# A graph network's MLP: first half interleaved with the edge stage, second half with transposed wide rows

### Which function is being tuned?

```python
# layer 2
neigh_mean = segment_sum(x[src], dst, n) / deg[:, None]
h = layer_norm(x @ W_self.T + neigh_mean @ W_neigh.T + bias) * gamma + beta
x = layer_norm(x + h)
# layer 3
msg = relu(x[src] + edge_attr @ W_edge + b_edge)
aggr = segment_sum(msg, dst, N)
h = (1.0 + eps) * x + aggr
h = gelu(layer_norm(h @ W1 + b1, g1, be1))     # 512 -> 1024
h = gelu(layer_norm(h @ W2 + b2, g2, be2))     # 1024 -> 512
h = layer_norm(x + h, gA, bA)
m = gelu(h @ M1) @ M2                          # 512 -> 1024 -> 512
x = layer_norm(x + layer_norm(h + m, gB, bB))
```

### What does the change do?

Layer 2 aggregates all ten tiles first, and transposes and multiplies them after that. The adjacency matrix is then free, and the first half's MLP weights are loaded and split in its place while the linear products run.

The edge stage is unrolled: one step for each edge tile, 160 of them, and 56 more. Each engine's step does its part of an edge tile and then a piece of the first MLP half, given by the distance `o` between the step and the one that closed the node window. The embedding is two tiles ahead, on three PSUM banks, where it was three ahead on four. The branch for unsorted edges is taken before the stage. The ten vectors of the MLP are loaded at the end of layer 2.

```diff
-AHEAD = 3
+AHEAD = 2
+GROUPS = ((0, 4), (4, 7), (7, 10))
...
+def closing(n):
+
+    return EPW * (n + 1) + MARGIN - 1 if n < NT - 1 else ET - 1
...
+        MLP_END = closing(NT - 1) + 56
+        EMBED, WINDOW, ROW, WIDE, DOWN = 0, 3, 5, 6, 7
```

SyncE, around the end of layer 2:

```diff
+            sp.wait_ge(aggregated, A_L2 + NT)
             sp.dma_start(w_edge_raw[:, 1], w_edge).then_inc(w_edge_loaded, 16)
+            for i in range(4):
+                raw = (up1_raw, down1_raw)[i // 2]
+                sp.dma_start(raw[:, i % 2 * KT:(i % 2 + 1) * KT], w3[:, i * KT:(i + 1) * KT]).then_inc(mlp_w_loaded[i % 4], 16)
...
             sp.wait_ge(x3_stored, 16 * NT)
+            sp.wait_ge(first_linear_done, R_L2 + NT)
+            for i in range(3):
+                sp.dma_start(bias_gamma_beta1[:, i], v1[i].partition_broadcast(P)).then_inc(mlp_vectors_loaded, 16)
+            for i in range(5):
+                sp.dma_start(vectors2[:, i], v2[i].partition_broadcast(P)).then_inc(mlp_vectors_loaded, 16)
+            for i in range(2):
+                sp.dma_start(gamma_beta_b[:, i], v2[5 + i].partition_broadcast(P)).then_inc(mlp_vectors_loaded, 16)
```

VectorE (`v.wait_ge(mlp_vectors_loaded, 160)` stands ahead of its first edge tile):

```diff
+            def mlp1(t):
+                for n in range(NT):
+                    o = t - closing(n)
+                    if o == 7:
+                        h0t_lo(n)
+                    if o == 13:
+                        y1_bias(n, 0)
+                    if o == 17:
+                        y1_bias(n, 1)
+                        y1_variance(n)
+                    if o == 20:
+                        y1_times_gamma(n)
+                    if o == 21:
+                        y1_norm(n)
...
+                    if o == 54:
+                        h4(n)
...
+                for t in range(MLP_END):
+                    if t < ET:
+                        edge(t)
+                    elif t == ET:
+                        message_lo(ET - 1)
+                    mlp1(t)
```

TensorE, layer 2 and the steps of the edge stage:

```diff
+            l2_transpose(0)
+            l2_transpose(1)
+            for n in range(NT):
+                l2_linear(n)
+                if n + 2 < NT:
+                    l2_transpose(n + 2)
...
+            def mlp1(t):
+                for n in range(NT):
+                    o = t - closing(n)
+                    if o == 4:
+                        h0_transpose(n)
+                    if 8 <= o < 16:
+                        up1_part(n, (o - 8) // KT, (o - 8) % KT)
+                    if o == 23:
+                        y1_transpose(n, 0)
+                    if o == 26:
+                        y1_transpose(n, 1)
+                    if 32 <= o < 40:
+                        down1_part(n, o - 32)
+                if 0 <= t - ET - 4 < 4:
+                    h4_transpose(t - ET - 4)
+                f, late = divmod(t - ET - 26, 2)
+                if 0 <= f < 8 and not late:
+                    up2_part(0, f)
...
+                for t in range(AHEAD):
+                    embed(t)
+                for t in range(MLP_END):
+                    if t + AHEAD < ET:
+                        embed(t + AHEAD)
+                    if t < ET:
+                        scatter(t)
+                    mlp1(t)
```

```diff
+            def up2_part(group, f):
+                i, w = 8 * group + f, width(group)
...
+                c = slice(f % 4 * P, (f % 4 + 1) * P)
+                for k in range(KT):
+                    q = f // 4 * KT + k
+                    nc.tensor.matmul(psum_bank[i % 3][:, 0:w], up2_hi[:, q, c], h4t[group][:, 0, k, 0:w], start=k == 0, stop=False)
+                    nc.tensor.matmul(psum_bank[i % 3][:, 0:w], up2_lo[:, q, c], h4t[group][:, 0, k, 0:w], start=False, stop=False)
+                    last = nc.tensor.matmul(psum_bank[i % 3][:, 0:w], up2_hi[:, q, c], h4t[group][:, 1, k, 0:w], start=False, stop=k == KT - 1)
+                last.then_inc(m_done, 1)
...
+            for n in range(*GROUPS[1]):
+                h4_transpose(n)
+            for f in range(8):
+                up2_part(1, f)
+            for n in range(*GROUPS[2]):
+                h4_transpose(n)
+            for n in range(*GROUPS[0]):
+                down2(n, 0)
+            for f in range(8):
+                up2_part(2, f)
+            for group in (1, 2):
+                for n in range(*GROUPS[group]):
+                    down2(n, group)
```

On ScalarE the transposed rows of groups 1 and 2 wait for the first half's last row:

```diff
+            def h4_upper(n, group):
...
+                if group == 1:
+                    a.wait_ge(h4_ready, NT)
+                if group == 2:
+                    a.wait_ge(m_done, 8)
```

More of the change, by code:

```diff
@@ L74, in whole, with splits @@
     return r % 4 == 1
-def splits(j, r):
-    return 2 * EPW * 3 // 4 * j + (sum(not whole(i) for i in range(r + 1)) if r >= -1 else -1)
+def splits(t):
+    return sum(not whole(i) for i in range(t + 1))
 def need(eng, sem, value, since=0):
@@ L355, in build @@
         x3_stored = sem("x3_stored")
-        w3_loaded = sem("w3_loaded")
-        w3_last_ready = sem("w3_last_ready")
+        mlp_w_loaded = [sem(f"mlp_w_loaded_{i}") for i in range(4)]
+        mlp_w_hi = sem("mlp_w_hi")
+        mlp_w_ready = sem("mlp_w_ready")
         edge_attr_arrived = [sem(f"edge_attr_loaded_{i}") for i in range(2)]
@@ L704, in _, with gather @@
-            with g.Else():
-                g.nop()
-            g.nop()
+            def gather(t):
+                need(g, edge_z_ready, t - 7)
+                at_ = t % 16
+                if t % 4 == 0:
+                    g.sem_inc(fence, 1)
+                    g.tensor_copy(gather_index[:, at_:at_ + 4], src_index[:, t:t + 4]).then_inc(gather_index_ready, 1)
+                    need(g, gather_index_ready, t // 4 + 1)
+                g.sem_inc(fence, 1)
+                g.indirect_dma_start(gathered(t), None, x3_table[:, :],
+                                     bass.IndirectOffsetOnAxis(ap=gather_index[:, at_:at_ + 1], axis=0)).then_inc(
+                                         rows_gathered[t % 8], 16)
+                if t % 4 == 3 and t >= 4:
+                    attr_lo(t // 4)
@@ L716, in h0 @@
                 need(g, x3_scaled, n + 1)
[L717 to L723 removed]
+                need(g, edge_window_copied, n + 1)
@@ new lines, in _ @@
+            general = g.value_load(flag[0:1, 0:1], min_val=0, max_val=ET * P)
+            with g.If(general > ET * P - N_EDGES):
+                with g.Fori(0, NT) as d:
+                    with g.Fori(0, ET) as t:
+                        g.wait_ge(message_summed, d * ET + t)
+                        g.sem_inc(fence, 1)
+                        g.tensor_copy(gather_index[:, 0:1], src_index[:, bass.ds(t, 1)]).then_inc(gather_index_ready, 1)
+                        g.wait_ge(gather_index_ready, d * ET + t + 1)
+                        g.sem_inc(fence, 1)
+                        g.indirect_dma_start(gathered_rows[:, 0], None, x3_table[:, :],
+                                             bass.IndirectOffsetOnAxis(ap=gather_index[:, 0:1], axis=0)).then_inc(rows_gathered[0], 16)
+                for t in range(MLP_END):
+                    mlp1(t)
+                g.nop()
@@ L750, in _ @@
+            with g.Else():
+                attr_lo(0)
+                for t in range(MLP_END + 8):
+                    if t < ET:
+                        gather(t)
+                    mlp1(t - 8)
+                g.nop()
+            g.nop()
+            for n in range(NT):
+                rstd(NT + n, n % 2, N_MLP)
+                rstd_outer(NT + n, n % 2, O_MLP)
         @block.scalar
@@ new lines, in _ @@
+            for n in range(NT):
+                b = n % 2
+                need(a, node_rows_transposed, n + 1, T_L2)
+                if n >= 2:
+                    need(a, first_linear_done, n - 1, R_L2)
+                nc.scalar.copy(x_agg_split2[:, b, 0, 0], psum_bank[6 * b])
+                nc.scalar.copy(x_agg_split2[:, b, 1, 0], psum_bank[6 * b + 1]).then_inc(rows_hi, 1)
+                if n == 2:
+                    a.wait_ge(w_edge_loaded, 16)
+                    nc.scalar.copy(w_edge_split[:, 0], w_edge_raw[:, 1]).then_inc(weights_hi, 1)
+                if n >= 3:
+                    mlp_hi(2 * n - 6)
+                    mlp_hi(2 * n - 5)
@@ new lines, in mlp1 @@
+            def mlp1(t, by_windows=True):
+                for n in range(NT):
+                    o = t - closing(n)
+                    if o == -4:
+                        scaled_x3(n)
+                    if o == 1 and by_windows:
+                        window_copy(n)
+                    if o == 6:
+                        h0t_hi(n)
+                    if o == 22:
+                        gelu1(n)
+                    if o == 24:
+                        y1t_upper(n, 0)
+                    if o == 27:
+                        y1t_upper(n, 1)
+                    if o == 46:
+                        gelu2(n)
+                if 0 <= t - ET - 6 < 4:
+                    h4_upper(t - ET - 6, 0)
+                if 0 <= t - ET - 16 < 8:
+                    mlp_hi(16 + t - ET - 16)
+                f, late = divmod(t - ET - 27, 2)
```

(168 more changed lines are left out.)

922 lines of the change are left out of this document (399 added, 523 removed).

### What did one profiled run look like?

The page is one execution under the profiler, slowest core; times in us unless marked ns, Lnnn a source line. Parts: engine busy times, 40 slices in busy tenths (PEclk is TensorE's granted clock), DMA queues, the critical chain, the costliest instruction groups (busy, mean ns, idle before and its releaser), DMA issues.

```text
span 1685.4 us, 21260 instructions
## 1 busy us (share of the span) xinstructions
PE 1553.4 (92%) x6952; PEld 1197.1 (71%) x6952; DVE 999.2 (59%) x1720; ACT 455.0 (27%) x715; POOL 421.0 (25%) x566
## 2 busy tenths in 40 slices
PE   8999999999999999999999899578887887999995
PEld 4447888788788787887878688445555555878884
DVE  8976653423334325223354746589999994798554
ACT  1013021212223123113232311034444443232220
POOL 0000100001011010012100212377777772342111
PEclk9999989999999999999999999799999998999997
DMA  2000021212313212125431101266666654110111
GB/s 92 1 2 6 26 87 51 75 50 83 116 50 110 89 50 100 50 109 219 171 119 57 44 19 50 88 205 213 201 209 199 213 163 131 32 32 26 44 38 44
DMA packets 51933, 154.36 MB, mean 92 GB/s; under 512 B 7840, under 2 KB 8096, under 8 KB 49184
## 3 DMA queue, kind: packets, MB, share of 16 engines
q1 hardware_dynamic: 32672, 90.63, 15.7%
q0 software_dynamic: 19200, 62.93, 11.3%
HBM read 122.07 MB, written 31.46 MB: 91 GB/s over the span
## 4 chain that ended last, share of the span: by engine, by line
PE 74%; DVE 9%; issue 5%; DMA 4%; POOL 4%; ACT 2%; DVEq 0%; SPq 0%; POOLq 0%; ACTq 0%
PE banks L1737 14%; PE banks L1739 13%; PE banks L1738 13%; PE banks L1802 11%; PE banks L1594 6%; PE banks L1725 3%; PE banks L1689 3%; PE banks L1835 3%; DVE messages L1410 2%; DMA gathered_more<-x_table,gather_index 2%; POOL gathered_more L684 1%; DVE edge_z L1427 1%; POOL gathered L684 1%; PE banks L1926 1%; DMA gathered<-x_table,gather_index 1%
## 5 line engine op out<-in xcount | busy, mean ns | idle before, releaser
L1737 PE MATMUL banks<-w_first,x_agg_split 128*128 128x512 f32 x400 | 160.5, 401 | 4.5 <-DVE x_agg_split L1352 2.5
L1739 PE MATMUL banks<-w_first,x_agg_split 128*128 128x512 f32 x400 | 156.8, 392 | 0.0
L1738 PE MATMUL banks<-w_first,x_agg_split 128*128 128x512 f32 x400 | 156.5, 391 | 0.0
L632 POOL DMA_DIRECT2D g_spill<-g_out x40 | 21.9, 546 | 492.7 <-DVE r_out L1234 446.6
L1737 PE MATMUL banks<-w_hi,split 128*128 128x512 f32 x320 | 132.5, 414 | 11.0 <-DVE split L1468 5.9
L1737 PE MATMUL banks<-w_second,h_transposed 128*128 128x512 f32 x320 | 125.6, 392 | 6.9 <-DVE h_transposed L1223 6.9
L1739 PE MATMUL banks<-w_hi,split 128*128 128x512 f32 x320 | 128.3, 401 | 0.0
L1738 PE MATMUL banks<-w_lo,split 128*128 128x512 f32 x320 | 128.0, 400 | 0.0
L1739 PE MATMUL banks<-w_second,h_transposed 128*128 128x512 f32 x320 | 125.3, 392 | 0.0
L1738 PE MATMUL banks<-w_second,h_transposed 128*128 128x512 f32 x320 | 125.1, 391 | 0.0
L1876 PE MATMUL banks<-w_edge_split,edge_attr_split 128*128 128x512 f32 x160 | 84.7, 529 | 35.5 <-POOL edge_attr_split L668 35.5
(11 more groups left out here) (231 smaller groups left out, 3429.3 us busy)
## 6 DMA issues: line engine op xcount, KB each, us to landing
w_stage<-in_w_dram SPq DMA_DIRECT2D x8, 2048.0 KB, 7.9
g_spill<-g_out POOLq DMA_DIRECT2D x40, 256.0 KB, 2.3
r_spill<-r_out POOLq DMA_DIRECT2D x40, 256.0 KB, 2.5
g_raw<-g_spill SPq DMA_DIRECT2D x8, 1280.0 KB, 8.3
r_ring<-r_spill SPq DMA_DIRECT2D x40, 256.0 KB, 2.7
edge_attr_raw<-in_edge_attr_dram SPq DMA_DIRECT2D x40, 256.0 KB, 2.6
w_raw<-in_w_dram SPq DMA_DIRECT2D x32, 256.0 KB, 3.6
x_for_residual<-x_spill SPq DMA_DIRECT2D x20, 256.0 KB, 2.5
```

Of the source, the lines that this page charges most:

```text
L1737: nc.tensor.matmul(out, xh[:, c], wh[:, k, :], start=start and k == 0, stop=False)
L1738: nc.tensor.matmul(out, xh[:, c], wl[:, k, :], start=False, stop=False)
L1739: last = nc.tensor.matmul(out, xl[:, c], wh[:, k, :], start=False, stop=stop and k == KT - 1)
```

### What were the times without the change?

| | |
|---|---|
| time, median of 3 runs | 1686.66 us (1680.32 to 1686.8) |
| span of the profiled execution | 1685.4 us |
| PE busy | 1553.4 us (92%) |
| VectorE busy | 999.2 us (59%) |
| ScalarE busy | 455.0 us (27%) |
| GpSimd busy | 421.0 us (25%) |
| chain that ended last, by engine | PE 74%, DVE 9%, issue 5%, DMA 4%, POOL 4%, ACT 2% |

### What was predicted before the run?

Layer 2 was taken as TensorE-bound, the edge stage VectorE-bound, the first MLP half TensorE-bound. Sum: 1685 - 22 (first half under edges) + 20 (layer 2) - 33 (second half) = 1650, rounded to 1645 us; range 1608 to 1690.

### Faster or slower?

Change in run time: +2.3%.

The kernel after takes 1725.68 us (median of 4 runs, 1723.78 to 1727.36) against 1686.24 us before: ratio 1.0231, 95% interval 1.0206 to 1.0256. It is slower, by 39 us; 1645 us was forecast, with a range to 1690.

What follows compares the result with a forecast made beforehand.

Steps and rivals of the forecast that it cites:

- an edge stage with VectorE 96% busy: Edge stage with the first MLP half under it: 361 us of VectorE work, at 96% busy 376 us.
- The last tile's chain: After the edge stage, the first half's last tile follows almost alone: about 45 us, partly filled with the first wide products.
- The second half's 33 us: Last first-half tile to end: no wide transposes, rows two deep, TensorE without stops; about 103 us, 33 us saved.
- Layer 2's loss: Layer 2: ten tiles at VectorE's 7.1 us, no longer under aggregation, cost 10 us; waiting for MLP vectors another 10 us.
- The way to slower that was named: Edge steps: waits in fixed order, embeddings two ahead, cost 0.4 us more each; 160 steps add 64 us, end 1709 us.

### Why was the prediction wrong?

**The main cause.** The first MLP half was moved under a stage whose bound is VectorE, and it brings its VectorE work along. From the first sum of an edge tile to the last row of the first half, VectorE was busy 401 of 474 us before and 405 of 478 us after. Interleaving could pay only by filling the 73 us in which VectorE stood idle there, and after the change it stands idle just as long: 42 us in the edge stage (28 before) and 32 us while the last four node tiles are finished. In the edge stage a node tile of the first half costs 12.7 us (43.1 us for a round of 16 edge steps with it, 30.4 us with the half put behind the edges); in the loop before it cost 12.8 us. With VectorE's busy time cut by 2.5 us for each node tile, the round became 2.6 us shorter, with the same matmuls and the same waits in the program. So the edge stage grew by 101 us, the end shrank by 99 us, and nothing paid for the price of the change in layer 2, 33 us, which with 5 us in untouched stages is the whole loss of 40 us.

**The step that failed: an edge stage with VectorE 96% busy.** The forecast added up VectorE's work in the edge stage to 361 us, 265 for the edges and 96 for the first half, and took 376 us for the stage. The work was right: 361.8 us were measured, and 264.3 us for the edges with the half put behind them. That 265 is so near is partly luck: it is 282 for the edges less 17 for weight splitting that leaves the stage, and measured were 274 and 10 less. But VectorE was busy only 90% of the stage, so it took 404 us. It had been 91% in the stage before, and nothing in the change was named that would raise it. Of VectorE's 42 idle us, 16.6 are waits for the embedding, which were 2.8 us before. With the half put behind the edges they were still 14.1 us, so they are not mainly the work of the interleaved pieces; the embedding that goes two tiles ahead and not three stands in both kernels, but was not tested by itself.

**The last tile's chain, forecast at 45 us, took 75.** When the edge stage ends, four of the ten rows of the first half are still to be written, in a fixed order made for interleaving. With no edge tiles between the pieces, that order took 16.8 us a tile in the run with the half put behind the edges, where the old loop took 12.8.

**The second half's 33 us did not come.** From the last row of the first half to the end 103 us were forecast, 113 measured. The forecast set its 103 against 136 us, which it counted in the kernel before from about 1549 us on. There the last row of the first half was written at 1570.1 us only, and from that row to the end it took 115 us, so 103 us would have saved 12. The wide transposes are gone, and the up products of four tiles in ten are done earlier: TensorE's busy time after that row falls from 97.7 to 91.3 us. But TensorE does not run on without stops, as was forecast: its idle time rises from 17.6 to 22.0 us. It also stands 8.9 us up to 1614.0 us, most of them ahead of that stretch, since the next group's rows wait for the first half's last row; from 1614 to 1620 us its granted clock is 0.51, the lower of its two levels, and its matmuls on 384 columns take 0.52 us there and 0.38 us once the clock is back at 1.00.

**Layer 2's loss was foreseen, at 10 us for the order and 10 for the vectors' wait; 33 were measured, and its largest single part was not seen.** The forecast gave VectorE 7.1 us a tile; it was 10.2 us beside GpSimd's weight subtractions and 8.3 us without them. With GpSimd's weight subtractions replaced by writes of zeros, 11.9 us came back; with these subtractions on VectorE itself, 4.9 us came back although VectorE had 11 us more to do. A VectorE operation with both tensor operands in SBUF stood still while GpSimd read SBUF: 1.67 us in place of 0.75. The Trainium skill, SBUF — State Buffer, section "Who interferes with whom", states this rule, and that a GpSimd operation which only writes does not block; both agree with the trace (0.75 us beside the zeros). The vectors' wait cost 7 us at the start, but with the wait moved to the first use the edge stage took 5.8 us longer: TensorE then stood 5.0 us at the first node tile until GpSimd had added its part, and VectorE 5.45 us behind it. With the subtractions and the wait both away, 14 us over the kernel before are left: the new order, in which VectorE's part of layer 2 no longer lies under the aggregation (the last row then began 139.8 us after the last expert aggregation, and 130.9 before the change), makes up 9 of them, and a later hand-over to the edge stage 5.

**The way to slower that was named came near in kind and not in size.** It had a step 0.4 us longer than planned, through waits in fixed order and embeddings only two ahead, and an end at 1709 us. A step took 2.52 us in the mean of the stage (403.0 / 160) in place of the planned 2.35, and what made it longer are VectorE's waits, 42 us in place of 15. They add some 27 us, not 64; that the end came out near 1709 us is luck, made by the other terms. The waits do not hold the step by themselves: cutting VectorE's busy time shortened it one to one. Whether a third embedding ahead would shorten them was not tried.

### What carries over to other kernels?

Before work is moved under another stage, add up each engine's busy time of both, and take the share of the time in which the bound engine will be busy from the stage as it runs: here VectorE's sum was right within 1 us, and 96% in place of the 91% that the stage showed made the forecast too short. What can be hidden is only what the bound engine of the stage is not asked for. Here a stage with TensorE 98% and VectorE 86% busy, put under one with VectorE 91% busy, hid nothing; the time moved. Work handed to an idle GpSimd is not free to VectorE either: look for its two-operand operations that last longer than their shortest.

### What was not expected of the hardware?

A GpSimd subtraction (1.7 us) that overlaps a VectorE operation with two SBUF operands makes that one last 1.67 us and not 0.75, while one that reads PSUM and SBUF (`edge_z`) stays at 0.69 us in all 160 tiles, 25 of which overlap an element-wise operation of GpSimd; a GpSimd write of zeros (0.53 us) has no such effect. An operation can last longer when it is made small: the second scale-and-shift of the first half took 1.27 us in the median on 1024 columns and 1.66 us on 64, since it came earlier and met GpSimd's addition (1.28 us) there.
